# Rotary tables spread from eight rows, two fp32 quads instead of four, query slots issued by ScalarE, and the maxima's last banks handed to the scores

## What was changed

The first half of the rotary tables is no longer loaded for all 128 partitions. Eight rows are loaded on ScalarE's queue and spread by two fp32 matmuls with a 0/1 matrix, and ScalarE and VectorE copy the two PSUM banks into the table. The second half of x is normalised by ScalarE alone; its inverse root comes from GpSimd. The six slots of the first half's query parts are issued by ScalarE instead of SyncE. The number of batches with fp32 maxima goes from four to two. When the last maxima unit has its banks, the banks 6 and 7 join the score units' ring. GpSimd clears kb only after the first half's normalised rows. The order texts of all engines are new. The diff, cut to its core:

```diff
-F32_BATCHES = 4
+F32_BATCHES = 2
...
+_s_banks, _ring_banks, _in_bank = [1, 0, 2], [4, 6], {}
+_last_max = [w for w in PE_ORDER if w[0] == "m"][-1]
+def _take(what, banks, into):
+    bank = banks.pop(0)
+    banks.append(bank)
+    into[what] = (bank, _in_bank.get(bank))
+    _in_bank[bank] = what
 for _w in PE_ORDER:
     if _w[0] in "mt" or (_w[0] == "a" and _w[1] > 0):
         RING_AT[_w] = len(RING_AT)
+        _take(_w, _ring_banks, RING_FROM)
+        if _w == _last_max:
+            _ring_banks.remove(6)
+            _s_banks[0:0] = [6, 7]
+            _in_bank[7] = _in_bank[6]
...
         # sync
-            sp.dma_start(rope[:, 0, 0:HALF], rope_in[:, 0, 0:HALF]).then_inc(rope_early, 16)
             sp.dma_start(wqk[:, 2:4, :].rearrange("p j d -> p (j d)"), first_in[:, 3 * D:5 * D]).then_inc(wk_in, 16)
-            sp.dma_start(rope[:, 1, 0:HALF], rope_in[:, 1, 0:HALF]).then_inc(rope_early, 16)
...
-            send_q(0, 0)
             load_tables()
             send_k(0, 0)
-            send_q(0, 1)
-            send_q(0, 2)
             send_k(0, 1)
-            send_q(1, 0)
             send_k(0, 2)
+            send_q(0)
+            send_q(1)
             send_k(1, 0)
             send_k(1, 1)
             send_k(1, 2)
-            send_q(1, 1)
+            send_q(2)
             load_rows(sp, 1)
-            send_q(1, 2)
...
         # gpsimd
+            pool.wait_ge(xn_done, HT)
             pool.memset(kb[:].rearrange("r h j t -> r (h j t)").bitcast(F32), 0.0).then_inc(kb_zeroed, 1)
...
+            def late_root():
+                pool.wait_ge(var_done, 2)
+                done(pool.tensor_scalar(rstd[:, HT:], mv[:, HT:, 1], EPS, None, ALU.add))
+                done(pool.tensor_tensor(rstd[:, HT:], rstd[:, HT:], minus_half[:, HT:], ALU.pow))
+                done(pool.tensor_tensor(shift[:], mv[:, HT:, 0], rstd[:, HT:], ALU.mult))
+                pool.tensor_scalar(shift[:], shift[:], -1.0, None, ALU.mult).then_inc(rstd_done, 1)
...
         # tensor
+            def spread_rope():
+                pe.wait_ge(spread_set, 1)
+                pe.wait_ge(base_in, 16)
+                for j in range(2):
+                    pe.matmul(ps[:, ROPE_BANK[j], :], spread[:], base[:, j, :], start=True, stop=True).then_inc(rope_spread, 1)
...
         # scalar
+            act.dma_start(base[:], rope_in[0:R:HPG, :, 0:HALF]).then_inc(base_in, 16)
...
+            def send_q(a):
+                act.wait_ge((q_part0, q_part1, q_part2)[a], 1)
+                act.wait_ge(qs_zeroed, 1)
+                for n in range(SLOTS):
+                    if Q_PART[n] == a:
+                        act.dma_start(*q_rows(0, n)).then_inc(q_in[0], 16)
...
-            act.wait_ge(var_done, 2)
-            act.activation(rstd[:, HT:], mv[:, HT:, 1], ACT.Sqrt, bias=eps[:]).then_inc(std_done, 1)
-            act.activation(probe[:], warm[:, 0:1], ACT.Exp)
...
+            def late_rows():
+                act.wait_ge(rstd_done, 1)
+                for t in range(HT):
+                    ins = act.activation(xn[:, HT + t, :], xk[:, HT + t, :], ACT.Identity, bias=shift[:, t:t + 1], scale=rstd[:, HT + t:HT + t + 1])
+                ins.then_inc(xn1_done, 1)
...
         # vector
+            dve.wait_ge(rope_spread, 2)
+            dve.tensor_copy(rope[:, 1, 0:HALF], ps[:, ROPE_BANK[1], :]).then_inc(rope_early, 1)
             rotary_q(0, 0)
             rotary_q(0, 1)
...
+            rotary_k(0, 0)
+            rotary_k(0, 1)
+            dve.wait_ge(k_read, 2)
+            dve.tensor_tensor(kprod[:, 0, 0], kprod[:, 0, 0], kprod[:, 0, 1], ALU.add).then_inc(k_rotated, 1)
             dve.wait_ge(x_in[2], 16)
             done(stats(range(HT, TILES)))
             variance(1)
-            rotary_k(0, 0)
```

The start of TensorE's order, before and after:

```diff
-    "m0 x m1 m2 q0 q1 k0 k1 m3 m4 v0 r0 m5 m6 m7 s0.0 m8 v1 r1 s1.0 m9 m10 r2 s2.0 m11 s3.0 m12 m13 s4.0 f0 r3 m14 m15 s5.0 p0.0 m16 s6.0 ..."
+    "m0 m1 m2 m3 x m4 q0 q1 k0 k1 f0 r0 m5 f1 m6 s0.0 m7 m8 v0 r1 m9 f2 s1.0 m10 m11 r2 v1 m12 s2.0 m13 s3.0 m14 s4.2 m15 p0.0 m16 s5.0 ..."
```

More of the change, by code:

```diff
@@ L96 @@
 PR = 16
-S_RING = 3
-M_RING = 2
 SETS = [((0, 1), 3), ((3,), NB - 2), ((2,), NB - 1)]
@@ L105 @@
 PE_TEXT = (
[4 rows of a table removed]
[4 rows of a table added]
 )
 ACT_TEXT = (
[4 rows of a table removed]
[4 rows of a table added]
 )
 DVE_TEXT = (
-    "h1 m0 m1 q0 q1 m2 k0 k1 m3 m4 h2 r0 m5 m6 m7 r1 m8 m9 m10 m11 m12 m13 m14 m15 m16 p0 m17 m18 t0 m19 m20 t1 t2 m21 m22 f2 m23 m24 m25 m26 t3 m27 m28 "
-    "m29 m30 m31 m32 r6 p4 m33 m34 m35 m36 m37 t4 r7 p5 m38 m39 o0 p6 r8 t5 p7 t6 t7 p8 t8 a1 o1 o2 "
+    "m0 m1 m2 m3 q0 q1 k0 k1 m4 r0 m5 m6 m7 m8 m9 f2 m10 m11 m12 m13 m14 m15 m16 m17 m18 m19 m20 m21 t0 m22 m23 m24 m25 m26 m27 m28 t1 m29 m30 m31 m32 m33 "
+    "m34 m35 m36 m37 p4 t2 m38 m39 r7 t3 p5 t4 t5 p6 a0 r8 t6 t7 o0 o1 p8 t8 a2 o2 "
 )
 POOL_TEXT = (
-    "k0 q1 k1 r1 m0 q2 r0 k2 z0 k3 q3 m1 m2 m3 m4 x0 m5 m6 m7 "
+    "l0 k0 k1 q1 z0 m0 r1 q2 r0 q3 k2 m1 k3 m2 x0 m3 m4 m5 m6 m7 "
 )
@@ L130 @@
 PE_ORDER, ACT_ORDER, DVE_ORDER, POOL_ORDER = _tokens(PE_TEXT), _tokens(ACT_TEXT), _tokens(DVE_TEXT), _tokens(POOL_TEXT)
-RING_AT, S_AT, S_READER, PV_AT = {}, {}, [], {}
+RING_AT, S_AT, PV_AT, RING_FROM, S_FROM = {}, {}, {}, {}, {}
+_s_banks, _ring_banks, _in_bank = [1, 0, 2], [4, 6], {}
[5 more added lines that the diff above has]
+    _in_bank[bank] = what
 for _w in PE_ORDER:
@@ L136 @@
         RING_AT[_w] = len(RING_AT)
+        _take(_w, _ring_banks, RING_FROM)
[3 more added lines that the diff above has]
+            _in_bank[7] = _in_bank[6]
     elif _w[0] == "s":
         for _c in range(SIDES):
-            S_AT[("s", _w[1], _c)] = len(S_READER)
-            S_READER.append(("e", _w[1], _c))
+            S_AT[("s", _w[1], _c)] = len(S_AT)
+            _take(("s", _w[1], _c), _s_banks, S_FROM)
     elif _w[0] in "rf" or _w in (("a", 0), ("o", 0)):
-        S_AT[_w] = len(S_READER)
-        S_READER.append(_w)
+        S_AT[_w] = len(S_AT)
+        _take(_w, _s_banks, S_FROM)
     elif _w[0] == "p":
         PV_AT[_w[1:]] = len(PV_AT)
-RING_LIST = sorted(RING_AT, key=RING_AT.get)
 MAX_READ = {w: n + 1 for n, w in enumerate(w for w in DVE_ORDER if w[0] == "m")}
@@ L173, in build @@
         rope = sb("rope", [P, 2, T])
+        base = sb("base", [HD, 2, HALF])
+        spread = sb("spread", [HD, P])
         mask_k = sb("mask_k", [P, P], BF16)
@@ L185, in build @@
         warm = sb("warm", [P, BANK], BF16)
-        probe = sb("probe", [P, 1])
+        probe = sb("probe", [P, 2])
         xk = sb("xk", [P, TILES, D])
@@ L227, in build @@
         ps = ctx.enter_context(nc.psum_tensor("ps", [P, 8, BANK], F32))
-        S_BANK = [1, 0, 2]
         PV_BANK = 3
-        RING_BANK = [4, 6]
         XT_BANK = [0, 1]
+        ROPE_BANK = [4, 5]
         Q_PLACE = [[(2, 0), (3, 0)], [(0, 0), (0, HQ)]]
@@ L239, in build @@
         identb_done, rope_early, rope_late = sem("identb_done"), sem("rope_early"), sem("rope_late")
+        base_in, spread_set, rope_spread = sem("base_in"), sem("spread_set"), sem("rope_spread")
         ones_set, mcut_zeroed = sem("ones_set"), sem("mcut_zeroed")
@@ L290, in queries, with bank_read, s_wait @@
             return slice(at, at + QB)
[L292 to L308, removed]
+        def bank_read(pe, last):
+            what, *n = last
+            if what == "s":
+                pe.wait_ge(exp_done, EXP_READ[("e", *n)])
+            elif what == "m":
+                pe.wait_ge(max_read, MAX_READ[last])
+            elif what == "t":
+                pe.wait_ge(attn_done, n[0] + 1)
+            elif what == "r" and n[0] not in DIRECT:
+                pe.wait_ge(staged[n[0]], 1)
+            elif what == "r":
+                pe.wait_ge(rows_in[n[0]], 2)
+            elif what == "f":
+                pe.wait_ge(pre_read, n[0] + 1)
+            elif what == "a" and n[0] == 0:
+                pe.wait_ge(aT_done[0], 1)
+            elif what == "a":
+                pe.wait_ge(result_done, n[0])
+            else:
+                pe.wait_ge(low_copied, 1)
+        def s_wait(pe, what):
+            bank, last = S_FROM[what]
+            if last is not None:
+                bank_read(pe, last)
+            elif bank == 1:
                 pe.wait_ge(xnT_done, 3)
-            elif at == 1:
+            elif bank == 0:
                 pe.wait_ge(q_read, 4)
@@ L313, in s_wait @@
                 pe.wait_ge(k_read, 4)
-            return S_BANK[at % S_RING]
+            return bank
         def set_columns(n):
@@ L326, in copy_rows @@
             n = len(BATCHES[b][2])
-            turned = ps[:, S_BANK[S_AT["r", b] % S_RING], :].bitcast(BF16)
+            turned = ps[:, S_FROM["r", b][0], :].bitcast(BF16)
             if b not in DIRECT:
@@ L348, in take_turned @@
                 engine.wait_ge(s_filled, S_AT["a", 0] + 1)
-                bank = S_BANK[S_AT["a", 0] % S_RING]
+                bank = S_FROM["a", 0][0]
             else:
                 engine.wait_ge(ring_filled, RING_AT["a", n] + 1)
```

(69 more changed lines are left out.)

## What the kernel has to compute

```python
x = x + attn(layernorm(x))          # x: (4, 1024, 128), 16 heads of 8
x = x + ffn(layernorm(x))
# attn
qkv = (x @ qkv_w + qkv_b).reshape(Bx, Tx, 3, H, HD).transpose(2, 0, 3, 1, 4)
q, k = _apply_rotary(q, rope), _apply_rotary(k, rope)
scores = jnp.einsum('bhqd,bhkd->bhqk', q, k) * scale
scores = jnp.where(causal_mask, -jnp.inf, scores)
out = jnp.einsum('bhqk,bhkd->bhqd', jax.nn.softmax(scores, axis=-1), v)
return out.transpose(0, 2, 1, 3).reshape(Bx, Tx, Dm) @ out_w + out_b
# ffn
y = jnp.real(jnp.fft.ifft(jnp.fft.fft(x) @ w_complex)) + bias
```

## Baseline

| | before |
|---|---|
| median of 3 runs | 102.98 us |
| lowest run | 102.08 us |
| profiled execution: its time | 101.8 us |
| profiled execution: span of the slowest core | 99.8 us |
| PE busy | 86.2 us (86%) |
| VectorE busy | 69.0 us |
| ScalarE busy | 56.1 us |
| GpSimd busy | 30.3 us |
| chain that ended last: SyncE's issuing of DMAs | 18% of the span |

### One profiled run, no edit

The page is one execution under the profiler, slowest core; times in us unless marked ns, Lnnn a source line. Parts: engine busy times, 40 slices in busy tenths (PEclk is TensorE's granted clock), DMA queues, the critical chain, the costliest instruction groups (busy, mean ns, idle before and its releaser), DMA issues.

```text
span 99.8 us, 3913 instructions; the slowest of 8 cores (98.6 to 99.8 us)
## 1 busy us (share of the span) xinstructions
PE 86.2 (86%) x1640; PEld 49.6 (50%) x1646; DVE 69.0 (69%) x150; ACT 56.1 (56%) x120; POOL 30.3 (30%) x66
## 2 busy tenths in 40 slices
PE   5988948999699968899999978999999999998730
PEld 1344314637267536655666355454436476665620
DVE  1581897699994659897999999939829907141531
ACT  3320399314426465386685878968886757674010
POOL 7970064977780230003004210030030006700050
PEclk9999999999999999999999999999999999999999
DMA  1877957895573210000000000000000000020000
GB/s 49 144 118 242 243 145 163 230 195 144 130 204 105 55 29 0 7 3 0 8 2 7 3 7 3 7 0 3 7 0 0 8 0 7 0 59 7 0 26 26
DMA packets 8504, 5.95 MB, mean 60 GB/s; under 512 B 1816, under 2 KB 7832, under 8 KB 8472
## 3 DMA queue, kind: packets, MB, share of 16 engines
q1 hardware_dynamic: 8200, 5.64, 23.9%
q10 hardware_dynamic: 288, 0.07, 0.3%
HBM read 3.03 MB, written 0.26 MB: 33 GB/s over the span
## 4 chain that ended last, share of the span: by engine, by line
PE 41%; SPq 18%; DVE 15%; DMA 10%; ACT 6%; issue 5%; POOL 1%; POOLq 1%; DVEq 0%; ACTq 0%
PE ps L745 17%; DVE hm L1004 11%; SPq L405 9%; PE ps L706 9%; DMA rope<-in_rope 7%; PE ps L658 5%; SPq L399 5%; DMA qs<-qparts 3%; ACT pr L907 2%; ACT qm L850 2%; PE ps L754 2%; PE ps L726 2%; SPq L364 1%; PE ps L552 1%; PE ps L760 1%
## 5 line engine op out<-in xcount | busy, mean ns | idle before, releaser
L907 ACT ACTIVATE pr<-ps 128x512 f32<-128x512 f32 (+3 forms) x80 | 40.0, 553 | 16.8 <-PE ps L726 11.3
L1004 DVE TENSOR_REDUCE hm<-ps 128x2 f32<-128x1024 f32 (+3 forms) x32 | 31.2, 1021 | 4.5 <-PE ps L658 3.4
L745 PE MATMUL ps<-pr,v 128*9 128x128 f32 (+3 forms) x432 | 18.8, 309 | 0.4 <-issue 0.3
L706 PE MATMUL ps<-qs,kb 64*64 64x128 bf16 (+3 forms) x432 | 15.6, 240 | 1.2 <-ACT pr L907 0.7
L1004 DVE TENSOR_REDUCE negm<-ps 128x2 f32<-128x1024 f32 (+3 forms) x16 | 12.5, 820 | 2.4 <-PE ps L665 2.3
L706 PEld LDWEIGHTS ps<-qs,kb 64*64 64x64 bf16 x432 | 8.8, 105 | 10.2 <-ACT pr L907 5.5
L658 PE MATMUL ps<-kprod,qm 64*64 64x512 f32 (+3 forms) x128 | 10.8, 441 | 2.5 <-issue 1.6
L745 PEld LDWEIGHTS ps<-pr,v 128*9 128x9 f32 x432 | 9.9, 90 | 6.1 <-issue 1.1
L658 PE MATMUL ps<-kb,qs 64*64 64x512 bf16 (+3 forms) x128 | 10.4, 347 | 1.8 <-DMA qs<-qparts 0.9
L552 PE MATMUL ps<-warm 128*128 128x512 bf16 x32 | 10.0, 452 | 1.7 <-DVE warm L967 1.2
L522 POOL CAST mcut<-negm 128x8 bf16<-128x8 f32 (+1 forms) x8 | 1.5, 191 | 29.9 <-DVE negm L1009 24.2
(11 more groups left out here) (125 smaller groups left out, 112.9 us busy)
## 6 DMA issues: line engine op xcount, KB each, us to landing
kb<-kparts SPq DMA_DIRECT2D x12, 128.0 KB, 3.1
qs<-qparts SPq DMA_DIRECT2D x12, 64.0 KB, 2.2
rope<-in_rope SPq DMA_DIRECT2D x2, 256.0 KB, 6.7
rope<-in_rope SPq DMA_DIRECT2D x1, 512.0 KB, 6.2
late<-in_late SPq DMA_DIRECT2D x1, 320.0 KB, 3.6
xk<-in_x_keys SPq DMA_DIRECT2D x2, 128.0 KB, 2.7
wqk<-in_first SPq DMA_DIRECT2D x2, 128.0 KB, 5.5
xk<-in_x_keys SPq DMA_DIRECT2D x1, 256.0 KB, 7.5
```

What stands on the lines that cost most here:

```text
L706: last[c] = pe.matmul(ps[QB * kh:QB * (kh + 1), banks[c], col:col + w], keys, qs[R * c:R * (c + 1), half, 2 * g + e, at:at + w], start=(c, ...
L745: mm = pe.matmul(ps[VQ * i:VQ * i + VC, PV_BANK, at:at + w], v[:, kt, c * PAIRS + 2 * g + e, :], pr[:, n % PR, c, col:col + w], start=(kt ...
L907: act.activation(pr[:, u % PR, c, 0:w], ps[:, S_BANK[S_AT["s", u, c] % S_RING], 0:w], ACT.Exp, scale=SCALE).then_inc(exp_done, 1)
L1004: ins = dve.tensor_reduce(to[:, :, x - xs[0]], ps[:, bank:bank + 2, col:col + n], AX_X, ALU.max, negate=True)
```

## Expected

The prediction took the kernel as bound first by the rotary tables' load, then by SyncE's queue, with TensorE the shared limit after. Savings 2.5 + 2.4 + 0.3 = 5.2 us, less 0.6, gave 98.4 us, range 95.3 to 101.2.

## On the chip

New time over old: 1.0138, so slower.

The changed kernel took 103.98 us (median of 20 runs, 102.58 to 105.76) against 102.75 us before (20 runs): the ratio is 1.0138, with a 95% interval of 1.010 to 1.0175. It is slower by 1.4%, where 98.4 us was forecast.

A forecast was written before the change was run, and what follows sets the result against it.

The forecast's parts named there:

- a delay priced at 0.6 us: Second half, batches 2 and 3: ScalarE's issuing, its four normalising passes and waits for the stacks give back 0.6 us.
- the banks handed to the scores: At the end: the banks given to the scores are worth perhaps 0.3 us.
- The start: Rotary tables at the start: with eight rows loaded first, kprod comes about 2.5 us earlier, first maxima near 12.8.
- The fp32 quads: Maxima on TensorE: two quads in bf16 instead of fp32 save 1.2 us each, 2.4 us in all.
- The queue: SyncE, 12 to 34 us: six of 24 slots to ScalarE, 3.8 us less queue, not added to the sum.
- strongest counter-case: Maxima from the third quad wait for stacks landing no earlier than about 21 us; TensorE idles; time 103 us.

The follow-up runs named there:

- the second profile of the changed kernel: The changed kernel itself, unedited, run again on another chip beside later variants: 103.82 us, ratio 1.023 to the kernel before.
- the first four variants: Changed kernel with banks 6 and 7 kept, old end order: 110.07 us; that order alone: 105.59; four dummy matmuls ahead of second-half maxima: 105.34, 106.57; all edits: 109.39.

## Review

### Why the prediction was wrong

**The main cause, a delay priced at 0.6 us.** The prediction saw that the second half of x would come later, and took 0.6 us off for this and for two batches that now wait for the stacks. That term is the one that failed most. The changed kernel normalises and turns the second half about 3.5 us later (19.3 against 15.8 us, medians of the cores): its statistics come after k's rotation, its root takes four operations on GpSimd, all four tiles go through ScalarE, and TensorE turns it behind four maxima units instead of one. SyncE moves the parts of q and k into the stacks slot by slot, and its queue then stands 2.5 us (slowest core) for the query parts made from the late half; with the second half put back it stands 0.2 to 0.5 us. TensorE, which has less fp32 work, reaches the first maxima of the second half before the last query slot has landed, and stands. On one or more of the eight cores it falls to half its clock, for 3 to 7 us, and the time is that of the slowest core. With the second half normalised and turned as before, and all else as changed, no core fell there in the profiled execution, and the kernel took 100.22 us, beside 103.82 us for the changed kernel on the same chip: 3.6 us less, more than the whole loss (the kernel before took 101.36 us there). The last slot was then issued 1.5 us earlier, and it also landed sooner after its issue, in 2.1 us on every core instead of up to 3.1; whether the earlier issue is the reason for the quicker landing stays open.

**The second cause, the end.** The prediction valued the banks handed to the scores at 0.3 us and saw no cost in them. With two of four banks gone, the last transpose, the last sets' sums and their results share one double bank. TensorE waits 3.1 us there and falls to the half clock, and the stretch from the last value matmul to the last result is 8.0 us (median) instead of 5.9. With banks of its own for the end it is 4.95 us on every core. The handing over itself is not the mistake: with the banks taken back the kernel took 110.07 us, beside 105.59 us with them handed over and the same order of work. So this term was mis-sized on both sides. In this order of work the banks are worth 5.9 us of scores, at a price of 2 to 3 us at the end; what they would be worth in the old order no run shows.

With both repaired, the second half back and the end in banks of its own, the kernel took 98.39 us, 3.0 us below the kernel before on that chip. The forecast was 4.6 us below.

**The start, forecast at 2.5 us, brought 0.3.** That the load of the tables stood ahead of the first product was read rightly, and that wait is gone. But the 2.45 us that VectorE had stood were not all to be won. The query projection that it multiplies started at 8.03 us on that core, and in the changed kernel VectorE starts 0.71 us after that projection does; by these rows the product could have started at about 8.7 instead of 10.33, 1.6 us earlier (an estimate). The spreading matmuls (1.98 us) then stand in TensorE's order ahead of x's transposes: on the slowest core x was turned at 9.03 us and not 6.61. The keys' sum came 0.8 us earlier (medians), and the ten warm-up matmuls behind the projections, which had ended 1.5 us before it on the slowest core, now end 0.6 us after it. The prediction took the load away and did not put its replacement on TensorE's own queue.

**The fp32 quads, forecast at 2.4 us, brought 2.2** in the two groups of maxima matmuls on the slowest core, part of which ran at the half clock, and 2.6 on the others. This step was right in kind and size.

**The queue, forecast to be 3.8 us shorter, was not earlier.** Six slots went to ScalarE, and SyncE issued its last query slot at 32.4 us instead of 32.6. The chain before showed SyncE's queue as the limit; once it was relieved, the queue waited for the late second half. The prediction treated a full queue as if its sources had been ready all along. It had also little to win at that point: in the kernel before TensorE stood 0.8 to 1.2 us for the last slot on three cores and 0.3 us or less on the other five. Its strongest counter-case named idle TensorE time from stacks that land late, which is what happened, but placed it at 21 us and in the first half's stacks; it was at 34 us and in the second half's.

**The clock is not in the prediction at all.** Before, every core was at the full clock from 7 to 97 us, in every wait. Of the 72 cores in the nine profiles of the changed kernel and its variants, 39 stood 1.55 to 3.35 us for the second half's last query slot, and 36 of these fell to the half clock during the stand or soon after it; of the other 33, which stood 1.04 us or less, one did. The Trainium skill, "TensorE: Matmul & The Clock Gate", section "What's actually happening", says that a monitor of the engine's activity holds the clock at half by default and that work releases it; the trace agrees, with 1.00 before the wait, 0.50 after it and on core 6 1.00 again from 42 us. The price is seen in when a core takes its last maximum. In the second profile of the changed kernel three cores that stood under 0.4 us took it at 68.9 to 70.0 us, two that stood 1.55 and 2.48 us and kept the clock at 70.8 and 71.2, and two that stood 2.03 and 2.23 us and fell at 73.5 and 74.0.

### What to carry to other kernels

Relieving a queue that the chain names brings only as much as its sources are early: follow the last transfer back to what makes it, and see whether the change moves that later. When TensorE saves work ahead of a wait whose end does not move, the saving turns into standing, and on several cores the slowest one's fall to the half clock can cost more than was saved. A buffer given away at the end of one phase has to be counted again in the phase after it: who needs two there, and what now stands in a row. And an engine's idle time ahead of a load is the most that an earlier load can bring, and less where its other input comes late as well.

### What was not expected of the hardware

The wait for the second half's last query slot differed between cores that run the same program: 0.49 to 1.76 us in the first profile of the changed kernel, none to 2.5 us in its second, and 1.6 to 3.4 us on nearly all cores of the chip that ran the first four variants. The landing of that slot goes with it. On the 33 cores that stood 1.04 us or less it landed 2.05 to 2.13 us after its issue; on 38 of the 39 that stood longer it took 2.31 to 3.83 us. So the long waits are made of a late issue and a slow landing together. In the kernel before three cores had the slow landing too (3.24 to 3.60 us) and stood 0.8 to 1.2 us; in the two kernels with the second half put back none of 16 had it. Whether the later issue brings the slow landing about, and why it is commoner on one chip than on another, was not found out. Not every long wait cost the clock: three cores, which stood 1.55 and 2.48 us (the changed kernel's second profile) and 2.35 us (with the end in banks of its own), stayed at 1.00, while one that stood 0.68 us fell.
